# Two gated attention and feed-forward layers: sort tables in an area of their own, lighter last groups, other lags in the feed-forward, paired scatters

## What was changed

The one-hot tables, the ladder they are compared with (a table of counts, loaded from memory) and their small inputs move from `X` to `area`, so sorting no longer waits for the stores of `X`; the ladder's load is issued after the last store of `X`, ahead of the gates. The loads of the late weights move from ScalarE's queue to SyncE's, and ScalarE makes the high halves of the router's rows in place of VectorE. In each attention layer's last group the late weights' split goes behind the group, the last bias addition goes under an earlier group, and VectorE forms the low half of the context in place of GpSimd. The feed-forward's first transposes and first bias product are issued between the last output jobs. In the feed-forward ScalarE rounds two tiles behind instead of one, GpSimd makes the diagonals three tiles ahead instead of two, and the output factor `D2` moves from VectorE to GpSimd. In the expert stage the two scatters of a tile wait for those of the tile before, not for each other.

```diff
-LAGS = {"small": 1, "multiple": 1, "transpose": 3, "evacuate": 3, "project": 4, "add": 4}
+LAGS = {"small": 1, "multiple": 2, "transpose": 3, "evacuate": 3, "project": 4, "add": 4}
...
-        ladder = xall[:, 5120:6144].bitcast(F16).rearrange("p (n i) -> p n i", i=PC)
+        ladder = oharea[:, 1024:2048].bitcast(F16).rearrange("p (n i) -> p n i", i=PC)
...
                 if g == 1:
                     store_x(NG - 1)
+                    sp.dma_start(ladder, count.bitcast(F16).rearrange("p (n i) -> p n i", i=PC)).then_inc(sem("ladder_in"), 16)
+                    sp.wait_ge(sem("late_out_even"), 16 * 2 * LATE)
+                    sp.wait_ge(sem("late_out_odd"), 16 * 2 * LATE)
+                if g >= 1:
+                    fetch(g - 1)
+            for n in range(NG - 1, 4 * LATE):
+                fetch(n)
...
-                for job in out_jobs(l, NG - 1):
-                    job()
+                c_hi, c_lo, p0, p1 = out_jobs(l, NG - 1)
+                c_hi()
+                if l == 0:
+                    xq_t(0, 0)
+                    pe.wait_ge(sem("wq_ready"), 2)
+                    pe.wait_ge(sem("fb_in"), 32)
+                    first_bias(0, 0)
+                c_lo()
+                p0()
+                p1()
...
                         k = TB * b + t
-                        behind(k, t, first)
                         hidden(b, t)
-                        if t == 0:
-                            xq_t(b, 1)
                         if not last and t == TB - 1:
                             xq_t(b + 1, 0)
+                        behind(k, t, first)
+                        if t == 1:
+                            xq_t(b, 1)
...
                         k = TB * b + t
-                        if t == 0:
-                            xq_copy(b, 1)
-                        evacuate(k, t, first)
                         gelu(k, t)
                         if not last and t == TB - 1:
                             xq_copy(b + 1, 0)
                         multiply(k, t, first)
+                        evacuate(k, t, first)
+                        if t == 1:
+                            xq_copy(b, 1)
...
+                def row_hi(g):
+                    act.wait_ge(sem("rxn_ready"), g + 1)
+                    after(act, ("rows_even", "rows_odd")[g % 2], 16 * (g // 2))
+                    after(act, "rT_ps", 2 * (g - 1))
+                    A.copy(xr[:, g % 2, :, 0:D], rxns[g % 2]).then_inc(sem("rhi_ready"), 1)
...
                 gi = NG * (l + 1) - 1
+                dve.wait_ge(sem("chi_ready"), gi + 1)
+                V_.tensor_tensor(cs[1], cx.rearrange("p t d -> p (t d)"), cs[0], ALU.subtract).then_inc(sem("clo_ready"), 1)
...
-                    V_.tensor_scalar(D2[:, c], A2[:, c], wsm[:, 3:4], None, ALU.mult)
...
-                dve.wait_ge(sem("x_out"), 16 * NG)
...
-                        after(dve, "scattered", 16 * (2 * j + s_ - 3))
+                        if s_ == 0:
+                            after(dve, "scattered", 32 * (j - 1))
...
-                    if back and n == at["bias"]:
+                    if back and n == at["bias"] and i < NG - 1:
                         add_bias(gi - 1, i - 1)
+                    if i == NG - 2 and n in (6, 7):
+                        add_bias(gi + n - 6, i + n - 6)
...
-                    for q in at["late"].get(n, ()):
-                        late_lo(gi, q)
+                    if i < NG - 1:
+                        for q in at["late"].get(n, ()):
+                            late_lo(gi, q)
...
+                def output_factor(k, t):
+                    c = slice(t % 4, t % 4 + 1)
+                    hold(pool, "s2_ready", k + 1)
+                    G.tensor_scalar(D2[:, c], A2[:, c], wsm[:, 3:4], 1.0, ALU.mult, ALU.mult).then_inc(sem("d2_ready"), 1)
+
                 def batch(b, first=False, last=False):
                     for t in range(TB):
-                        if not last or t < TB - 2:
-                            unscale(TB * b + t + 2)
...
                         hidden_rsqrt(TB * b + t, t)
+                        if not last or t < TB - 3:
+                            unscale(TB * b + t + 3)
+                        if t or b:
+                            output_factor(TB * b + t - 1, (t - 1) % TB)
...
                         hold(pool, "ey_out", n + 1)
-                        hold(pool, "scattered", 16 * n)
+                        hold(pool, "scattered", 32 * j)
```

More of the change, by code:

```diff
@@ L229, in build @@
         xr = ra.take([2, GT, 2 * D], F16)
+        xrT0_at = ra.a
         xrT0 = ra.take([2, KC, GN], F16)
@@ L232, in build @@
         xsT = ra.take([2, 2, KC, ST], F16)
-        rxn = area[:, xsT0:xsT0 + GT * D].rearrange("p (t d) -> p t d", t=GT)
+        rxns = [area[:, a:a + GT * D].rearrange("p (t d) -> p t d", t=GT) for a in (xsT0, 2048)]
         ra.a = 8 * M + 2 * NT + NT + 4 * E
@@ L272, in build @@
         b2t = xall[:, 6144:8192].rearrange("p (e n) -> p e n", e=E)
-        ohL = [xall[:, b * 1024:(b + 1) * 1024].bitcast(F16).rearrange("p (n i) -> p n i", i=PC) for b in range(2)]
-        ohH = [xall[:, 2048 + b * 1024:2048 + b * 1024 + PC * NSC // 2].bitcast(F16).rearrange("p (n i) -> p n i", i=PC) for b in range(2)]
-        pos16, phi16, code16 = (xall[:, a:a + n // 2].bitcast(F16) for a, n in ((4800, TOPK * NT), (4832, TOPK * NT), (4864, NT)))
-        ladder = xall[:, 5120:6144].bitcast(F16).rearrange("p (n i) -> p n i", i=PC)
-        cmpb = xall[:, 4096:4096 + NSP * E].rearrange("p (j e) -> p j e", e=E)
+        oharea = area[:, 0:4 * M]
+        ohL = [z.bitcast(F16).rearrange("p (n i) -> p n i", i=PC) for z in (oharea[:, 0:1024], area[:, xrT0_at:xrT0_at + 1024])]
+        ladder = oharea[:, 1024:2048].bitcast(F16).rearrange("p (n i) -> p n i", i=PC)
+        oh_n = PC * NSC // 2
+        ohH = [oharea[:, 2048 + b * oh_n:2048 + (b + 1) * oh_n].bitcast(F16).rearrange("p (n i) -> p n i", i=PC) for b in range(2)]
+        cmpb_at = 2048 + 2 * oh_n
+        cmpb = oharea[:, cmpb_at:cmpb_at + NSP * E].rearrange("p (j e) -> p j e", e=E)
+        pos16, phi16, code16 = (oharea[:, cmpb_at + NSP * E + a:cmpb_at + NSP * E + a + n // 2].bitcast(F16)
+                                for a, n in ((0, TOPK * NT), (TOPK * NT // 2, TOPK * NT), (TOPK * NT, NT)))
+        assert cmpb_at + NSP * E + TOPK * NT + NT // 2 <= 4 * M
         lated = nc.dram_tensor("late", (LATE, P, 8 * M), F16, kind="Internal").ap()
@@ L355, in store_x, with fetch @@
                 sp.dma_start(xout[:, t, :], X[:, t, :]).then_inc(sem("x_out"), 16)
+            def fetch(n):
+                cols = slice(n % 4 * 2 * M, (n % 4 + 1) * 2 * M)
+                sp.dma_start(WE[:, E - LATE + n // 4, cols], lated[n // 4, :, cols]).then_inc(sem("late_loaded"), 16)
             layer_loads(0)
@@ L633, in attention @@
                     batch(l, b, first=b == 0, last=b == B - 1)
-                for job in out_jobs(l, NG - 1):
-                    job()
-            TQ, YB = 6, (7, 0)
-            def ffn():
[L639 to L651, removed]
+                c_hi, c_lo, p0, p1 = out_jobs(l, NG - 1)
@@ new lines, in attention, with xq_t @@
+                c_hi()
[7 more added lines that the diff above has]
+                p1()
+            TQ, YB = 6, (7, 0)
+            def xq_t(b, v):
+                pe.wait_ge(sem("z_ready"), 2 * b + v + 1)
+                if v:
+                    pe.wait_ge(sem("xqT_ready"), 2 * b + 1)
+                dst = ps[:, 1, :].bitcast(F16).rearrange("p (c n) -> p c n", c=KC)
+                for c in range(KC):
+                    for t in range(GT):
+                        last = T.transpose(dst[:, c, t * P:(t + 1) * P], low_halves(y8[:, GT * v + t, c * P:(c + 1) * P]), idf)
+                last.then_inc(sem("xqT_ps"), 1)
@@ L653, in hidden, with first_bias @@
+            def first_bias(k, t):
+                after(pe, "gl_ready", k - 1)
+                pe.wait_ge(sem("diag_ready"), k + 1)
+                for h in range(2):
+                    T.matmul(ps[:, HB[t % 2] + h, :], diag[:, t % 4, :], fb1c[:, h * 512:(h + 1) * 512], start=True, stop=False)
+            def ffn():
                 def hidden(b, t):
                     k = TB * b + t
-                    after(pe, "gl_ready", k - 1)
-                    pe.wait_ge(sem("diag_ready"), k + 1)
@@ L657, in hidden @@
-                    for h in range(2):
-                        T.matmul(ps[:, HB[t % 2] + h, :], diag[:, t % 4, :], fb1c[:, h * 512:(h + 1) * 512], start=True, stop=False)
+                    if k:
+                        first_bias(k, t)
                     if t % GT == 0:
@@ L872, in half @@
                         m_t(gi + 1, qp)
-                    for step, q in at["late"].get(n, ()):
-                        late_hi(gi, step, q)
+                    if gi % NG < NG - 1:
+                        for step, q in at["late"].get(n, ()):
+                            late_hi(gi, step, q)
             def late_hi(k, step, q):
```

(90 more changed lines are left out.)

11 lines of the change are left out of this document (1 added, 10 removed).

## The computation

```python
# x: (4, 1024, 256); context: (4, 77, 256)
x = x + tanh(g_xattn[0]) * xattn0(layernorm(x), ctx)   # 16 heads of 16
x = x + tanh(g_ffn[0]) * bitffn(layernorm(x))          # 256 -> 1024 -> 256
x = x + tanh(g_xattn[1]) * xattn1(layernorm(x), ctx)
x = x + tanh(g_ffn[1]) * moe(layernorm(x))             # 8 experts, the best 2 of each token
...
# bitlinear, used twice in bitffn with a gelu between
xn = rmsnorm(x)
xq = round(xn * 127 / max(abs(xn))) / (127 / max(abs(xn)))   # by row
wq = ternary(w)
y = xq @ wq.T + b
...
# moe
probs = softmax(x @ Wr.T); top_v, top_i = top_k(probs, 2); top_v = top_v / sum(top_v)
for e in range(8):
    h = gelu(x @ W1[e].T + b1[e])
    out = out + (h @ W2[e].T + b2[e]) * w_e   # w_e: the token's weight for e, or 0
```

## Where the time went without the edit

| | us |
|---|---|
| time, median of three runs | 1230.99 |
| the profiled execution: its time, its span | 1234.9, 1233.0 |
| TensorE busy | 1028.2 (83%) |
| VectorE busy | 889.2 (72%) |
| GpSimd busy | 669.4 (54%) |
| ScalarE busy | 579.4 (47%) |
| first attention | 0 to about 283 |
| feed-forward | 283 to about 448 |
| second attention | 448 to about 711 |
| router, sorting | 711 to about 779 |
| experts | 779 to the end |

### One profiled run, no edit

The page is one execution under the profiler, slowest core; times in us unless marked ns, Lnnn a source line. Parts: engine busy times, 40 slices in busy tenths (PEclk is TensorE's granted clock), DMA queues, the critical chain, the costliest instruction groups (busy, mean ns, idle before and its releaser), DMA issues.

```text
span 1233.0 us, 28513 instructions
## 1 busy us (share of the span) xinstructions
PE 1028.2 (83%) x9367; PEld 743.8 (60%) x9428; DVE 889.2 (72%) x2037; ACT 579.4 (47%) x1083; POOL 669.4 (54%) x584
## 2 busy tenths in 40 slices
PE   6678888768878876788888664699999999999996
PEld 2345555544444442455555453588888888888885
DVE  4877888776999878688886787366666666666663
ACT  1456665547888963666655440222333223322331
POOL 4257777766667553577776600245454454445453
PEclk6789999989999996999999865699999999999998
DMA  9011111204111100111112185222222323223220
GB/s 310 3 35 36 35 36 35 74 18 139 46 59 52 35 35 1 35 53 53 53 64 76 52 260 171 70 40 44 43 45 43 50 43 51 40 47 49 45 41 17
DMA packets 55965, 74.99 MB, mean 61 GB/s; under 512 B 11154, under 2 KB 44308, under 8 KB 55764
## 3 DMA queue, kind: packets, MB, share of 16 engines
q1 hardware_dynamic: 38420, 46.13, 11.8%
q0 software_dynamic: 15168, 19.50, 9.7%
q10 hardware_dynamic: 2304, 8.39, 2.1%
HBM read 48.69 MB, written 27.13 MB: 61 GB/s over the span
## 4 chain that ended last, share of the span: by engine, by line
PE 51%; DVE 25%; POOL 9%; issue 5%; ACT 5%; DMA 3%; SPq 0%; POOLq 0%; another core or an unknown queue 0%; ACTq 0%; DVEq 0%
PE ps L780 17%; PE ps L794 16%; DVE WE L1113 5%; POOL area L1643 2%; POOL WE L1612 2%; PE ps L494 2%; DVE area L1188 2%; DVE WE L1096 2%; PE ps L562 2%; PE ps L768 1%; DVE WE L1350 1%; PE ps L545 1%; PE ps L547 1%; PE ps L546 1%; DVE WE L1128 1%
## 5 line engine op out<-in xcount | busy, mean ns | idle before, releaser
L1003 ACT ACTIVATE X<-ps,b1t 128x256 f32<-128x256 f32 x312 | 131.0, 471 | 334.5 <-PE ps L780 334.5
L1753 POOL DMA_INDIRECT out<-area x78 | 129.4, 1659 | 206.6 <-DMA out<-area 118.7
L780 PE MATMUL ps<-area,WE 128*128 128x256 f16 x1872 | 217.1, 276 | 5.2 <-DVE area L1495 3.4
L794 PE MATMUL ps<-WE,X 128*128 x1872 | 210.6, 273 | 0.0
L780 PEld LDWEIGHTS ps<-area,WE 128*128 x1872 | 183.8, 99 | 35.3 <-issue 10.5
L794 PEld LDWEIGHTS ps<-WE,X 128*128 128x128 f16 x1872 | 181.6, 98 | 20.3
L1643 POOL TENSOR_TENSOR area<-WE,area 128x512 f16<-128x512 f32 (+1 forms) x112 | 135.4, 1210 | 85.6 <-ACT WE L860 83.8
L857 ACT ACTIVATE area<-ps 128x512 f16<-128x512 f32 (+1 forms) x160 | 96.1, 601 | 104.0 <-remote 67.9
L1745 POOL DMA_INDIRECT area<-rows,area x82 | 83.7, 1021 | 94.5 <-DVE area L1531 59.4
L1113 DVE TENSOR_REDUCE WE<-ps 128x8 bf16<-128x616 f32 x128 | 101.3, 797 | 37.4 <-PE ps L494 36.8
L562 PE MATMUL ps<-WE,area 128*128 128x51 f16 (+1 forms) x1920 | 76.9, 187 | 43.9 <-DVE area L1188 19.2
(11 more groups left out here) (226 smaller groups left out, 1955.0 us busy)
## 6 DMA issues: line engine op xcount, KB each, us to landing
area<-ew SPq DMA_DIRECT2D x24, 512.0 KB, 3.9
WE<-late ACTq DMA_DIRECT2D x16, 512.0 KB, 6.4
WE<-ew SPq DMA_DIRECT2D x8, 512.0 KB, 5.3
late<-WE SPq DMA_DIRECT2D x8, 512.0 KB, 3.0
late<-area SPq DMA_DIRECT2D x8, 512.0 KB, 2.8
out<-X SPq DMA_DIRECT2D x8, 512.0 KB, 4.7
rows<-area SPq DMA_DIRECT2D x8, 512.0 KB, 4.5
X<-x SPq DMA_DIRECT2D x3, 1024.0 KB, 12.1
```

What stands on the lines that cost most here:

```text
L780: last = T.matmul(ps[:, H1 + q, (m % 2) * ST:(m % 2 + 1) * ST], lw, xsT[:, par, w, c, :], start=n == 0, stop=n == 5)
L794: last = T.matmul(ps[:, YB2[s_], 0:D], hid[:, par, w, m * ST + s_ * P:m * ST + (s_ + 1) * P], rw, start=n == 0, stop=n == 3 * MC - 1)
L1003: last = A.activation(gel[:, q, v * ST:(v + 1) * ST], ps[:, 1 + q, v * ST:(v + 1) * ST], ACT.Gelu, bias=b1t[:, bass.ds(e * MC + 2 * q + v, ...
L1753: G.indirect_dma_start(out, bass.IndirectOffsetOnAxis(ap=scatter_now[:, par, s_:s_ + 1], axis=0), yb[:, par, s_, :], None, bounds_check=B ...
```

## On the chip

Run time went down by 0.51%.

With the change the kernel took 1225.53 us (median of six runs, 1223.74 to 1229.06) where the kernel before, timed with it, took 1232.51 us. The ratio is 0.9949, with a 95% interval of 0.9928 to 0.9970: faster by 0.5%, 6 to 7 us, where the terms of the forecast add up to 27 us.

A forecast was written before the change was run, and what follows sets the result against it. ScalarE or VectorE was to bind feed-forward batches at about 40 us, DMA bytes the router; the expert stage keeps its length up to its tail. Savings 6 + 4 + 8 + 5 + 4 = 27 us give 1204, taken as 1205; range 1191 to 1217 us.

The forecast's parts named there:

- The feed-forward: Feed-forward batches of eight tiles: a small VectorE operation moves to GpSimd, 42.00 to about 40 us; 8 us in all.
- The slower outcome that the forecast named: Feed-forward: GpSimd's output factor waits for VectorE's scale, diagonals issue late, 32 us lost, about 1236 us; slower by over 0.5%: 0.02.
- The end of layer 0: Layer 0's attention end: late low half of context (3.33 and 2.13 us) leaves the path, feed-forward starts under output projection; 6 us.
- The end of layer 1: Layer 1's attention end: the 2.32 us bias addition on GpSimd between two softmax splits leaves the path; 4 us.
- Router and sorting: Before the first one-hot table: the 4.06 us wait for the ladder goes, with 1 us of small operations; 5 us.
- The tail: End of the expert stage: four scatters issue 3.54 us apart; halves that don't wait for each other save about 4 us.

## Review

### Why the prediction was wrong

The forecast was 1205 us with a range of 1191 to 1217 us; the kernel took 1225.53 us. The direction was right; the size was not. Of the 21 us that stayed out, 12 are the feed-forward and 10 the two attention ends; the other stretches gave slightly more than forecast. With the output factor back on VectorE, which undoes the loss in the feed-forward, the kernel took 1221.89 us, still above the range.

**The feed-forward: 8 us of gain forecast, 4.2 us of loss measured. This is the step that failed most.** It said that VectorE is busy 39.94 of 42.00 us in a batch of eight tiles, that moving one small operation a tile (the output factor) to GpSimd frees 1.7 us of that, and that ScalarE no longer waits for the newest scale: about 40 us a batch. The batch grew to 43.57 us instead, with VectorE busy 42.15. The moved operation waits on GpSimd for VectorE's scale, and GpSimd's bias additions and weight splits stand behind it in its queue, so the wait set them off just as VectorE began its passes over the staged weights. The two engines lock each other out: an f32 scaling of 0.69 us took up to 2.88, ending about its own length after the GpSimd pass that it met. The 16 f32 scalings took 30.8 us together, against 15.6 before; with the 16 passes that make the high halves it was 41.8 against 34.5. With the factor back on VectorE alone the f32 scalings took 11.1 us, the stretch from first to last addition fell from 146.7 to 137.1 us, and the kernel's ratio to the kernel before from 0.9949 to 0.9880. With the factor left on GpSimd behind the long passes the stretch was 136.8 us, and with only VectorE's order changed, so that its weight passes came ahead of the scale, 138.3 us. The other parts of the feed-forward's change were thus worth 5.4 us of that stretch, and the factor's place cost 9.6; counted from the last rounding of layer 0's context, since the first addition moves too, it is 5.3 and 7.9. In the kernel before, the move alone lengthened the stretch by only 2.2 us: it is harmful together with the new lags and order.

The rows to see it in were there: before the change the same VectorE scaling had taken 0.69 us in some tiles and up to 2.73 in others. Busy time on VectorE was in part waiting, and the forecast took it for work. The slower outcome that the forecast named, GpSimd held by its wait for the scale and handing on late diagonals, had the right place but the wrong mechanism: TensorE waited for late diagonals 2.5 us in the whole feed-forward, against 1.1 before; it was VectorE's own passes that came late. With the weight passes first, GpSimd waited for the scale for 22.4 us in all instead of 15.7, and the stretch was still 8.4 us shorter.

**The end of layer 0: 6 us forecast, nothing measured.** The forecast read 3.33 us of the chain as GpSimd, busy with weight splits, coming late to the low half of the context. That reading was wrong: GpSimd sat idle there, for 3.37 us, until VectorE had rounded the context, and only the 2.13 us of the low half itself could go. Moved to VectorE, the low half took 3.25 us, beside GpSimd's first bias additions of the feed-forward, where it took 1.23 us in layer 1 with GpSimd idle, and 1.57 us where other edits let those additions start later: the same kind of meeting again. Two bias additions, moved into the last group but one, lengthened that group from 29.6 to 34.0 us while the last group shrank from 23.0 to 20.7; with them put back, the two groups together fell by 2.1 us. The feed-forward's first bias product started 7.9 us sooner and VectorE's first scale 4.0 us sooner, at 288.67 us, only for VectorE to wait 5.00 us for the first expert weights, whose load is released by layer 0's last addition. That addition came no sooner: 10.6 us after the last rounding of the context, against 10.5 before. From its end the load took 10.2 us to be there, 4.0 of them while SyncE issued eight other loads; another order of these loads was not tried. The forecast counted the start of a stage as its gain and did not ask what the stage waits for next. Taking the bias product out from under the projection helped little: the projection then ran at a lower granted clock, 4.58 us instead of 2.79.

**The end of layer 1: 4 us forecast, 0.1 us measured.** From the last rounding of the context to the router's first low half it took 4.4 us instead of 6.6. What stands ahead gave that back: the last two groups took 49.0 us instead of 47.8, and the groups before them 0.9 us more. Why is open, since three other kernels with the same bias order took 47.5 us for the last two.

**Router and sorting: 5 us forecast, 5.1 measured.** The wait for the ladder, 4.06 us, went whole, and the router's groups, with the DMA engines busy 0.93 of the stretch, gained little.

**The tail: 4 us forecast, 4.5 measured.** Scatters of a tile that don't wait for one another issue 1.87 us apart instead of 3.54.

### What to carry to other kernels

Before a small operation moves to another engine, ask what its wait holds back in that engine's queue, and what the first engine does just after it signals: a wait between VectorE and GpSimd sets the time at which their long passes start, and passes that lock each other out then meet again and again, as 10 of the 16 f32 scalings did here. Compare the shortest and the longest time of one VectorE instruction before its busy share is taken for work. Before "issue" in the chain is put down to a busy engine, look in the timeline whether that engine was busy. And when a stage starts sooner, look for the load or the signal it will wait for next, and for what released that.

### What the runs showed of the hardware

- VectorE's `tensor_scalar` and GpSimd's `tensor_tensor` on SBUF ran one after the other wherever they met in the timelines above: 0.69 us alone, 2.50 to 2.88 us when issued behind a GpSimd pass that takes 2.13 to 2.35 us by itself. It goes both ways: a GpSimd pass issued 0.01 us after a VectorE pass of 0.68 us took 2.88 us instead of 2.35. VectorE's `tensor_tensor` with two inputs in SBUF was lengthened too, 3.25 us beside GpSimd's bias additions against 1.23 us with GpSimd idle. VectorE's `tensor_reduce` over the gelu's rows kept its 1.2 us in every kernel, also where such a GpSimd pass ran beside it.
- The 24 products of the last output projection of layer 0 took 2.8 us with a granted clock of 1.00 in the five kernels in which the bias product ran just ahead of them, and 5.29, 4.58 and 4.06 us, with a mean clock of 0.50, 0.60 and 0.67, in the three in which it did not. The bias product itself took 3.40 us at a mean clock of 0.54 ahead of them in the changed kernel, and 1.98 us at 1.00 behind them in the kernel before.
- Up to the first rounding of the context, where the feed-forward edits cannot act, the profiled executions took between 78.3 and 83.8 us. Spans were therefore compared by stretches, not by their ends.
